# The order of VectorE's work inside a step of two fused 3x3 convolutions: difference behind the maximum, the maximum one step later

**Trace summary.** One profiled execution on the slowest core, in us unless ns is written; L12 is line 12 of the kernel. 1 busy time (PEld: TensorE's weight loads), 2 busy tenths in 40 slices (PEclk: granted clock), 3 DMA queues, 4 the chain that ended last, 5 costly groups with the idle time before them and its releaser, 6 DMA issues. The chain is left out here.

```text
span 4959.2 us, 61263 instructions
## 1 busy us (share of the span) xinstructions
PE 4917.7 (99%) x21048; PEld 3975.2 (80%) x21048; DVE 4284.3 (86%) x3619; ACT 2633.8 (53%) x2481; POOL 2925.8 (59%) x1102
## 2 busy tenths in 40 slices
PE   8999999999999999999999999999999999999998
PEld 7788888888888888788888888888888888888886
DVE  6678888888888889999788888888888888888876
ACT  4455555555555555555555555555555555555553
POOL 3234444444444446777666766666666666666665
PEclk9999999999999999999999999999999999999999
DMA  4567766666666666777688888888888888888864
GB/s 132 155 167 192 187 178 161 168 159 164 159 165 160 164 158 176 186 188 186 186 258 252 259 259 260 258 255 259 259 259 253 260 259 258 253 260 260 256 172 128
DMA packets 675192, 1032.47 MB, mean 208 GB/s; under 512 B 206906, under 2 KB 272442, under 8 KB 674874
## 3 DMA queue, kind: packets, MB, share of 16 engines
q1 hardware_dynamic: 674034, 1028.41, 73.6%
q10 hardware_dynamic: 840, 0.07, 0.0%
HBM read 546.32 MB, written 403.88 MB: 192 GB/s over the span
## 5 line engine op out<-in xcount | busy, mean ns | idle before, releaser
L588 POOL TENSOR_TENSOR xl_a<-xt_a,xh_a 128x1024 fp32r<-128x1024 f32 x584 | 1420.8, 2433 | 1986.3 <-ACT xh_a L660 1979.0
L756 PE MATMUL P<-hh_a,w2hn 128*128 128x512 f32 x3456 | 1370.2, 396 | 6.4 <-ACT P L677 3.8
L756 PE MATMUL P<-xh_a,w1hn 128*128 128x512 f32 x3456 | 1365.6, 395 | 9.6 <-ACT P L668 5.4
L760 PE MATMUL P<-hh_a,w2ln 128*128 128x512 f32 x3456 | 1371.4, 397 | 0.0
L758 PE MATMUL P<-xl_a,w1hn 128*128 128x512 f32 x3456 | 1368.1, 396 | 0.0
L758 PE MATMUL P<-hl_a,w2hn 128*128 128x512 f32 x3456 | 1366.8, 395 | 0.0
L760 PE MATMUL P<-xh_a,w1ln 128*128 128x512 f32 x3456 | 1364.4, 395 | 0.0
L947 DVE TENSOR_TENSOR diff_a<-yt_a 128x1024 f32<-128x1024 f32 x584 | 1317.6, 2256 | 5.2
L677 ACT ACTIVATE P<-P,bias,keep 128x1024 f32<-128x1024 f32 x576 | 678.0, 1177 | 1179.4 <-PE P L760 1179.4
L668 ACT ACTIVATE P<-P,bias,keep 128x1024 f32<-128x1024 f32 x576 | 677.4, 1176 | 1078.6 <-PE P L760 1052.3
L598 POOL TENSOR_TENSOR ot_a<-yt_a,rt_a 128x1024 f32<-128x1024 f32 x365 | 1198.1, 3283 | 18.8 <-DVE yt_a L939 17.9
(11 more groups left out here) (118 smaller groups left out, 1678.6 us busy)
## 6 DMA issues: line engine op xcount, KB each, us to landing
xt_a<-in_x SPq DMA_DIRECT2D x1168, 192.0 KB, 3.4
out<-ot_a SPq DMA_DIRECT2D x730, 192.0 KB, 2.8
fy_a<-y_scratch SPq DMA_DIRECT2D x96, 1024.0 KB, 5.9
out<-fy_a SPq DMA_DIRECT2D x96, 1024.0 KB, 5.4
y_scratch<-yt_a SPq DMA_DIRECT2D x438, 192.0 KB, 2.7
xt_a<-in_x SPq DMA_DIRECT2D x1168, 64.0 KB, 3.1
rt_a<-rr_scratch SPq DMA_DIRECT2D x365, 192.0 KB, 3.4
hh_a<-hh_a SPq DMA_DIRECT2D x576, 66.0 KB, 2.4
```

What stands on the lines that cost most here:

```text
L588: nc.gpsimd.tensor_tensor(out=data(xl, s % 2), in0=xt[:, s % XR, :, :], in1=data(xh, s % 2).bitcast(F32), op=ALU.subtract).then_inc(x_spli ...
L756: nc.tensor.matmul(out, wh[:, k, :], high[:, slot, at:at + W], start=False, stop=False, skip_group_check=True)
L760: last = nc.tensor.matmul(out, wl[:, k, :], high[:, slot, at:at + W], start=False, stop=(k == 2), skip_group_check=True)
```

**Timings so far.**

- median of 3 runs: 4962.04 us (4960.58 to 4964.9)
- profiled execution: 4960.96 us, span 4959.2 us
- granted TensorE clock, mean: 0.997
- TensorE matmul busy: 4917.7 us (99%), 21048 instructions
- VectorE busy: 4284.3 us (86%)
- ScalarE busy: 2633.8 us (53%)
- GpSimd busy: 2925.8 us (59%)

**Task.**

```python
x = relu(conv3x3(x, w1) + b1)            # x is 16 x 16 x 512 x 512, float32
x = conv3x3(x_relu, w2) + b2 + x_in      # y, with the residual
x_left = pad(y[..., :W-1], left=1)       # y moved one column to the right
xc = y - x_left                          # the difference
In_max = abs(xc).max()                   # sets the quantisation step lsb
x1 = round(xc / lsb) * lsb
# for image 0 alone, in blocks of 8 x 8 pixels:
rr = a least-squares fit of each of the 16 channels by channels 0, 1 and a constant,
     quantised, kept where the squared error is at most 10, else x1
return rr + x_left
```

**Modification.** VectorE's loop over the steps runs one iteration longer. In an iteration t it used to do: difference of step t-5, low h of step t-1, y of step t-4, maximum of step t-5, then chunk work. Now it does: low h of step t-1, y of step t-4, maximum of step t-6, difference of step t-5, then chunk work. The guess of the quantisation step, on VectorE and GpSimd, moves by one iteration with the maximum.

```diff
--- before.py
+++ after.py
@@ -621,7 +621,7 @@
             for t in range(N + LAG + 1):
                 if t + 1 < N:
                     low(t + 1)
-                if flag is None and t == GUESS + LAG + 2:
+                if flag is None and t == GUESS + LAG + 3:
                     pool.wait_ge(guess_part, 1)
                     nc.gpsimd.partition_all_reduce(guess[:, 1:2], guess[:, 0:1], 128, bass.bass_isa.ReduceOp.max
                                                    ).then_inc(guessed, 1)
@@ -1016,21 +1016,21 @@
                 scales_of(p, nc, sc_link, sc, p.amax[:, :])
                 nc.vector.memset(part[:, 3:4], 0.0).then_inc(scaled, 1)
 
-            for t in range(N + LAG + 2):
-                u = t - LAG - 2
-                if u >= 0:
-                    diff_of(STEPS[u])
+            for t in range(N + LAG + 3):
+                u = t - LAG - 3
                 if 1 <= t <= N:
                     low(t - 1)
                 if 0 <= t - LAG - 1 < N:
                     y_of(STEPS[t - LAG - 1])
                 if u >= 0:
                     max_of(STEPS[u])
+                if 0 <= u + 1 < N:
+                    diff_of(STEPS[u + 1])
                 if flag is None and u == GUESS - 1:
                     dve.wait_ge(y_max, GUESS)
                     nc.vector.tensor_reduce(guess[0:INNER, 0:1], maxes[0:INNER, 0:GUESS], op=ALU.max, axis=AX.X
                                             ).then_inc(guess_part, 1)
-                if flag is None and t == GUESS + LAG + 5:
+                if flag is None and t == GUESS + LAG + 6:
                     dve.wait_ge(guessed, 1)
                     scales_of(p, nc, sc_link, sc, guess[:, 1:2])
                     nc.vector.memset(part[:, 3:4], 0.0).then_inc(scaled, 1)
```

**Effect.** The edit hardly moved the run time (+0.38%).

| | before | after |
|---|---|---|
| median | 4961.61 us (6 runs, 4960.48 to 4964.9) | 4981.99 us (6 runs, 4974.0 to 4985.57) |
| ratio | 1 | 1.0038, 95% interval 1.0028 to 1.0049 |
| profiled span | 4959.2 us | 4978.9 us |

The change costs 20 us. The same stretches as in the earlier trace rows, of the changed kernel, show that nothing happened there: TensorE starts as many matmuls per 1000 us as before.

What follows compares the result with a forecast made beforehand. The prediction took TensorE to bound the kernel. Steady state at 0, give or take 2 us, and the end at +2.3 to +3.6 us were summed as +2.3: 4962.0 + 2.3 = 4964.3 us, between 4960 and 4968.

Steps and rivals of the forecast that it cites:

- TensorE bounds the kernel: Whole kernel: 21048 matmuls at 0.233 us take about 4906 of 4959.2 us; only start, end and a few stalls can change.
- In steady state nothing is reordered that matters: Steady state: low h and y still come behind the same VectorE work; 0, give or take 2 us.
- The collisions may trade lengths: Steady state: chunk or final work and one difference change places beside GpSimd; a difference takes 1.23 us alone, 2.4 to 3.4 beside it.
- ScalarE waited only 22.1 us for low h in all of 5 ms: Steady state: ScalarE's small wait for low h, 22.1 us, supports a change of 0, give or take 2 us.
- The tail adds 2.3 us: Behind the last y: one more maximum (1.14 us) and difference (1.2 or 2.5 us) with nothing hiding VectorE; +2.3 to +3.6 us.
- The strongest way to a loss: Final additions beside GpSimd's additions grow by over 2 us, delaying low h; 0.2 us lost at each of 96 gives 4983 us.

**Why the prediction was wrong: its sum was taken where VectorE has slack.**

The main cause of the loss: the difference between y and its left neighbour now stands right behind the maximum, where it runs beside GpSimd's addition of the result, and in one stretch VectorE has no time for that. From 1860 to 2400 us, where the last chunks of the fit run beside those additions, a difference takes 2.46 us instead of 1.68, VectorE's load goes from 7.95 to 8.52 us a step, and TensorE needs 8.39. VectorE falls behind, low h (the low part of the first convolution's result, which VectorE forms) comes late, ScalarE's seed waits for it up to 9.2 us, TensorE up to 4.7, and 81 matmuls or 18.9 us are lost. The kernel before took 4961.61 us and the changed one 4981.99 us, where 4964.3 was predicted. The new order alone, without the later maximum, took 4982.25 us; the changed kernel with the new order undone in 63 of VectorE's 590 iterations, those of this stretch, took 4962.84 us. With GpSimd's additions there cut to one column (the kernels then leave rows of the output out) it was 4957.73 us with the change and 4957.54 without.

The loss is concentrated: 68 of the 81 matmuls are missing from 1980 to 2020 us (127 instead of 170) and from 2140 to 2160 us (62 instead of 87). In each of the two, one step of VectorE became long, from one low h to the next 15.4 us instead of 10.9 and 15.3 instead of 9.9. The longer difference is 1.3 us of that. The larger part is that VectorE, now late, runs a chain of tiny instructions of the chunk work beside GpSimd's work, where in the first of the two steps three of them took 5.8 us instead of 0.6 and in the second four took 6.8 instead of 0.7. In the first step of the kernel before, the chain was over (at 2002.73 us) just as GpSimd's next work began (2002.78). In the other 480 us of the stretch VectorE's load was 8.24 us a step, still just under the 8.39, and 13 matmuls are missing. So the loss began with the difference's collision, which took most of the slack, and these second collisions made most of each of the two long stalls. No run removed one kind of collision and left the other, so no share of the 18.9 us is put to either.

Point by point:

- **TensorE bounds the kernel.** Right on average and not enough. The prediction read VectorE's 889 busy us out of 1000 in stretches that the loss doesn't touch. In the stretch that decides, it was busy 508.14 of 540 us, 94%, already in the kernel before.
- **In steady state nothing is reordered that matters, 0 give or take 2 us.** This is the step that failed: it put the steady state at nothing, and there the change cost 18.9 us. It noticed that low h and y come behind the same work as before, and that is so. But how long that work takes depends on what runs on GpSimd beside it, and in one stretch VectorE had too little time left for the difference.
- **The collisions may trade lengths.** True of one stretch, where it costs and gains nothing. From 2600 to 4500 us the differences went from 2937 to 2497 ns and the final additions of VectorE from 3253 to 4490 ns; in sum 930.2 us before and 930.5 after. It is false where the partner of the exchange can't collide: the chunk's reduction takes 1.21 us beside GpSimd or not. All chunk work together gave back 0.2 us a step (2.42 instead of 2.62 us) for a difference 0.8 us longer. The Trainium skill says what sets the two instructions apart, in "SBUF — State Buffer", section "Who interferes with whom": a VectorE instruction with two inputs in SBUF contends with a GpSimd one that reads SBUF, the loser waits for the whole instruction, and a tensor_reduce never contends. The trace agrees with both: 1.22 us against 2.53 for the difference, 1.21 for the reduction throughout.
- **ScalarE waited only 22.1 us for low h in all of 5 ms.** The prediction took the small sum for a sign of slack everywhere (and it is the sum from 1000 to 4800 us; over the whole span it is 26.3 us in 11 waits). All ten of these waits lie between 1860 and 2400 us, and they mark where the slack is used up; after the change the stretch has 18 with 69.3 us in sum.
- **The tail adds 2.3 us.** VectorE's part was sized well, 2.4 us against 2.3: from the start of the last y to the small reductions it was 6.00 us and became 8.40. But the prediction held that nothing at the end hides VectorE, and that was wrong. The verdict starts 10.66 us behind the start of the last y before and 10.85 after, 0.2 us later, because before the change GpSimd's reduction over partitions didn't start when its input was ready (4948.9) but at 4951.24, 6.1 us behind its last addition. After the change it starts 6.3 us behind it, right when the input is there. With the later maximum alone the kernel took 4962.56 us, the same as before within its interval.
- **The strongest way to a loss: final additions beside GpSimd grow and hold low h.** The mechanism was the right one, put in the wrong stretch. The final additions grew by 1.24 us, not by over 2, and 4290 matmuls per 1000 us still started there, as differences grew shorter by 0.44 us. That its price of 4983 us lies near the measured 4981.99 is luck: it came from 0.2 us at each of 96 final additions, and the loss was made elsewhere.

That VectorE's time makes at least most of it, and not the later place of the chunk's outputs, is shown by the old order with a reduction of 0.58 us added in each of 62 steps there: the same 8.52 us a step, and 4977.62 us, with the tiny instructions held in the same way (2.07, 2.05 and 4.38 us). The remaining 4 us between it and the change weren't separated, and the runs of the two overlap.

Part of the 18.9 us is TensorE's clock. In the longest stall TensorE was idle for 4.73 us, from 2013.8 to 2018.5 us, and the granted clock read 1.00, 0.63 and 0.52 in these three stretches of the changed kernel (1.00 is the higher of its two levels, 2.4 GHz, and 0.5 would be the lower, 1.2 GHz):

```profile
2008.00:2016.00 8.00, 5.82 (x25) 4.34 (x23) 7.62 (x12) 0.07 (x1) 6.58 (x3) 1.00 0.22 63
2016.00:2020.00 4.00, 1.46 (x4) 1.17 (x5) 4.00 (x4) 2.69 (x3) 1.57 (x1) 0.63 0.30 60
2020.00:2024.00 4.00, 4.00 (x11) 3.12 (x10) 3.97 (x3) 1.48 (x2) 3.25 (x2) 0.52 1.02 199
```

From 2016 to 2024 us it is busy 5.46 us and starts 15 matmuls, where 0.233 us each would give 23; that is 1.9 us. At 2152 to 2160 us, behind 4.21 us of idling, where the clock reads 0.69 and 0.88, it is 6.61 us busy with 23 matmuls instead of 28: 1.2 us. TensorE's busy time in the whole stretch fell from 537.43 to 523.83 us, so 13.6 of the 18.9 us are waiting; about 2 us are neither, and weren't located.

**What to carry to other kernels.**

Find the stretch in which the second busiest engine has the least slack, and cost the change there: work per step of that engine against the step of the bounding one, and for single steps with much work as well, since the average hid two steps of 15 us here. A few waits that all lie in one stretch say more than their sum over the span. When two instructions change places, look at what runs on GpSimd in each place: VectorE's two-input instructions (2.53 us instead of 1.22 here) and small tensor_scalar ones (2.07 instead of 0.23) belong where GpSimd is idle, its reductions (1.21 us in either place) beside GpSimd's work, wherever VectorE has no time to spare. Where it had some, from 2600 to 4500 us, the same exchange cost nothing.

**What the hardware showed that was not expected.**

A tiny instruction can be held as long as a large one. In the changed kernel, two of VectorE's tensor_scalar instructions on 8 elements a partition took 2.07 and 2.05 us beside GpSimd's products of 2.13 and 2.12 us; the same two in the kernel before took 0.23 and 0.17 us:

```profile
2008.91 1.67 DVE L794 TENSOR_TENSOR tb_a<-tb_a 128x8 f32<-128x8 f32 x1
2010.61 2.07 DVE L800 TENSOR_SCALAR tb_a<-tb_a,scales 128x8 f32<-128x8 f32 x1
2012.71 2.05 DVE L800 TENSOR_SCALAR tb_a<-tb_a 128x8 f32<-128x8 f32 x1
```

```profile
2010.52 2.13 POOL L633 TENSOR_TENSOR cp_a<-cd_a,ca_a 128x1024 f32<-128x1024 f32 x1
2012.61 2.12 POOL L635 TENSOR_TENSOR cp_a<-cd_a,ca_a 128x1024 f32<-128x1024 f32 x1
```

Each ends within 0.04 us of the product beside it. The low h behind them is the one that ScalarE waited 9.2 us for. In the other long stall it was the same with even smaller ones: two tensor_tensor on 4 elements a partition took 4.49 us together, where before they took 0.36.

GpSimd's reduction over partitions started no sooner than 6.1 us after its previous instruction in both kernels, although its input was ready 2.3 us earlier in one of them. The Trainium skill states, in "GPSIMD Engine Reference", section "2.1 Instruction dispatch", that the first call of a freshly loaded kernel on GpSimd also pays about 6 us for loading its code. The 6.1 us agree with that. But this was not the first such reduction: the one for the guess, at 123 us in the kernel before and 133 us in the changed one, had also come 6.1 us after the instruction before it, so the time was paid twice. That it is this load was not tested.
